# Warm-up products over 32 instead of 128 rows at the head of a four-layer graph network

## What was changed

The warm-up products at TensorE's head read only the first 32 partitions of the tile of ones, as stationary and as moving operand, where they read all 128. Their number (13), their columns (128 and 512), their banks and their place in the program stay. The later calls of `kept_warm` stay as they were.

```diff
+WARM_ROWS = 32
...
             pe.wait_ge(s_strip_set, 1)
             for k in range(4):
-                mm(cols(D3, k), ONER[:, 0:P], ONER[:, 0:P], start=True, stop=True)
+                mm(cols(D3, k), ONER[0:WARM_ROWS, 0:P], ONER[0:WARM_ROWS, 0:P], start=True, stop=True)
             pe.wait_ge(s_pad_set, 1)
 
-            kept_warm(7)
-            kept_warm(2, K[1])
+            for out in (D3,) * 7 + (K[1],) * 2:
+                mm(out[:, :], ONER[0:WARM_ROWS, 0:P], ONER[0:WARM_ROWS, :], start=True, stop=True)
             first_conv(0, 0)
             messages(0, 0)
```

## The program it belongs to

```python
x = layernorm(x + L0(x, adj))   # convolutions, distances, messages, gated update
x = layernorm(x + L1(x, adj))   # attention: sigmoid(q k^T * scale) * adj, normalised by degree
x = layernorm(x + L2(x, adj))   # hyperbolic: expmap0(adj @ logmap0(x))
x = layernorm(x + L3(x, adj))   # D^-1/2 (adj + I) D^-1/2 (x W^T + b), relu

def L0(x, adj):
    h = relu(bn1(conv1d(x, conv1_w)))              # one tap
    x_conv = relu(bn2(conv1d(h, conv2_w)) + x)     # 17 taps
    s = x @ w_se.T + b_se
    A = exp(-squared_distances(s)) * adj
    msg = relu(x @ w_msg.T + b_msg)
    return gru([x_conv, A @ msg], x)
```

## Where the time went without the edit

| | |
|---|---|
| time, median of 3 runs | 106.19 us (106.02 to 106.23) |
| the profiled execution | 107.26 us; span of its slowest core 105.2 us |
| spans of the 8 cores | 103.2 to 105.2 us |
| TensorE busy (matmuls) | 96.8 us, 92% of the span |
| VectorE, ScalarE, GpSimd busy | 75.4, 59.0, 43.4 us |
| share of the last-ending chain | TensorE 66%, VectorE 15%, DMA 6%, ScalarE 5% |
| DMA | 5.72 MB, nearly all of it in the first fifth of the span |

### Its profile

One profiled execution on the slowest core, in us unless ns is written; L12 is line 12 of the kernel. 1 busy time (PEld: TensorE's weight loads), 2 busy tenths in 40 slices (PEclk: granted clock), 3 DMA queues, 4 the chain that ended last, 5 costly groups with the idle time before them and its releaser, 6 DMA issues.

```text
span 105.2 us, 1878 instructions; the slowest of 8 cores (103.2 to 105.2 us)
## 1 busy us (share of the span) xinstructions
PE 96.8 (92%) x573; PEld 78.3 (74%) x573; DVE 75.4 (72%) x268; ACT 59.0 (56%) x137; POOL 43.4 (41%) x80
## 2 busy tenths in 40 slices
PE   6996999999999999999979999999999989999810
PEld 5785899988579976678844556579799969889700
DVE  3243899989809820588689973477999699899991
ACT  4116879867615135345664664497380587549830
POOL 7610000000999901304431476365500198991551
PEclk9999999999999999999999999999999999999995
DMA  2689999500000000000000000000000000000033
GB/s 78 115 221 362 307 323 334 200 0 0 0 0 9 0 0 0 0 0 0 0 3 0 0 3 6 0 0 0 0 0 3 6 0 0 0 0 0 3 100 100
DMA packets 3757, 5.72 MB, mean 54 GB/s; under 512 B 290, under 2 KB 1828, under 8 KB 3748
## 3 DMA queue, kind: packets, MB, share of 16 engines
q1 hardware_dynamic: 3748, 5.61, 17.3%
HBM read 5.09 MB, written 0.52 MB: 53 GB/s over the span
## 4 chain that ended last, share of the span: by engine, by line
PE 66%; DVE 15%; DMA 6%; ACT 5%; issue 2%; POOL 1%; SPq 1%; POOLq 1%; ACTq 0%; DVEq 0%
PE PS_CONV L1233 12%; PE PS_D L1227 11%; PE PS_D L1328 7%; DMA X_IN<-in_xT 6%; PE PS_K L1233 5%; PE PS_K L1227 3%; PE PS_K L1424 3%; DVE A L904 2%; DVE LATE L924 2%; PE PS_CONV L1251 2%; PE PS_K L1402 2%; PE PS_D L1296 2%; PE PS_K L1462 2%; PE PS_D L1251 2%; PE PS_D L1244 2%
## 5 line engine op out<-in xcount | busy, mean ns | idle before, releaser
L388 POOL TENSOR_TENSOR WL<-LATE,WH 128x1152 fp32r<-128x1152 f32 x1 | 3.2, 3242 | 20.8 <-ACT WH L503 20.8
L1233 PE MATMUL PS_CONV<-H1H,WH 128*128 128x256 f32 x36 | 11.5, 319 | 0.0
L399 POOL TENSOR_TENSOR SD<-MV,POW 128x2 f32<-128x2 f32 x8 | 6.0, 759 | 11.6 <-DVE MV L799 11.5
L1233 PE MATMUL PS_CONV<-H1L,WH 128*128 128x256 f32 x36 | 10.1, 282 | 0.0
L1233 PE MATMUL PS_CONV<-H1H,WL 128*128 128x256 f32 x36 | 10.1, 282 | 0.0
L904 DVE TENSOR_TENSOR A<-A,ADJ 128x512 f32<-128x512 f32 x8 | 7.1, 895 | 3.7 <-ACT A L583 3.7
L1240 PE MATMUL PS_D<-ONER 128*128 128x512 f32 x23 | 8.0, 484 | 0.0
L1328 PE MATMUL PS_D<-A,MSG 128*128 128x512 f32 x16 | 7.8, 592 | 0.0
L1233 PEld LDWEIGHTS PS_CONV<-H1H,WH 128*128 128x128 f32 x36 | 6.8, 189 | 1.3 <-issue 0.7
L1233 PEld LDWEIGHTS PS_CONV<-H1L,WH 128*128 128x128 f32 x36 | 6.8, 188 | 0.8 <-issue 0.7
L1233 PEld LDWEIGHTS PS_CONV<-H1H,WL 128*128 128x128 f32 x36 | 6.8, 189 | 0.0
(11 more groups left out here) (249 smaller groups left out, 314.3 us busy)
## 6 DMA issues: line engine op xcount, KB each, us to landing
ADJ<-in_adjT SPq DMA_DIRECT2D x2, 1024.0 KB, 12.4
LATE<-in_even SPq DMA_DIRECT2D x1, 576.0 KB, 7.7
LATE<-in_gates SPq DMA_DIRECT2D x1, 576.0 KB, 12.1
LATE<-in_odd SPq DMA_DIRECT2D x2, 256.0 KB, 6.6
out<-OUT SPq DMA_DIRECT2D x3, 128.0 KB, 1.8
X_IN<-in_xT SPq DMA_DIRECT2D x2, 128.0 KB, 3.8
X_IN<-in_xT SPq DMA_DIRECT2D x1, 256.0 KB, 6.7
WF<-in_plain SPq DMA_DIRECT2D x1, 256.0 KB, 11.4
```

What stands on the lines that cost most here:

```text
L388: Q.tensor_tensor(WL[:, S_IH:S_ALL], W_GATES, WH[:, S_IH:S_ALL].bitcast(F32), ALU.subtract).then_inc(rest_gates, 1)
L399: Q.tensor_tensor(SD[g][:, layer, 1, of_half(half)], MV[g][:, layer, 2, of_half(half)], POW[:, 1, 0:2], ALU.pow).then_inc(ev[f"ln{layer}_r ...
L1233: last = mm(out, w[:, at_col + k * P:at_col + (k + 1) * P], h[:, k:k + PH], start=(k == 0 and i == 0), stop=(k == count - 1 and i == 2))
```

## Measured

The edit cost 1.8% of the run time.

With the change the kernel takes 108.44 us (median, 108.28 to 109.56) against 106.21 us before; the ratio is 1.0175, with a 95% interval of 1.0117 to 1.0232. It is slower, by 1.2 to 2.3%. Executions in which some cores stay at a granted clock near 0.82, or that are over 1.5% above the fastest of the same kernel, are left out of every ratio here.

What follows compares the result with a forecast made beforehand. The prediction took TensorE's head as the bound, where only the clock could matter: 106.2 us + 0 for the products + about 1.4 for the later rise = 107.6 us, range 106.0 to 108.3.

Steps and rivals of the forecast that it cites:

- The products themselves cost the same time: Warm-up products at TensorE's head: columns and count stay, so their own time should change by 0 us.
- The clock follows the rows at work: TensorE's head: if the clock follows working rows, now a quarter of the array's, its rise comes later.
- The rise comes one step of 2.8 us later: TensorE's clock on core 2 rises at 10.3 us, not 7.5; 1.4 to 2.0 us lost, about 1.4 in the sum.
- A core that waits for its x loses less: Cores waiting at TensorE's head for x, 0.91 us on core 2, lose less than 1.4 to 2.0 us.
- A delay at the head counts in full: TensorE's head to the end: core 2 starts summed taps at 12.91 instead of 12.05 us, ends at 105.2 instead of 104.3.
- The strongest way to the other side: TensorE's clock rises by busy time alone, whatever rows work; time stays 106.2 us; within 0.2% had chance 0.37.

## Looking back

### Why the prediction was right in direction and short in size

The main cause of the outcome: the warm-up products over 32 rows did not raise TensorE's clock. The cores went on at 1.2 GHz, the lower of its two levels, until 9.2 to 11.7 us instead of 4.5 to 7.2 us, in a stretch where TensorE has no slack. Leaving all 13 products out gave 108.16 us and rises at 8.7 to 11.7 us, against 108.44 us with them over 32 rows and 106.21 us with them over 128, so at 32 rows they buy nothing that these runs can show.

- *The products themselves cost the same time.* Right: nine of 512 columns take 3.29 and 1.05 us over 32 rows, to the digit what they take over 128 on a core at 1.2 GHz. The Trainium skill says the same of a single product of 32 rows ("TensorE: Matmul & The Clock Gate", Why this matters for your kernels); the trace agrees.
- *The clock follows the rows at work.* Right, and shown from three sides. Four 32-row products side by side on the four row strips brought the time back (ratio 1.0002, 0.9978 to 1.0027), with no warm-up product over 32 rows. With 128-row products whose stationary tile was zero in 96 rows the clock rose at 5.0 to 7.9 us in two runs, so it is the span of the rows and not the non-zero arithmetic. And TensorE was busy without a gap in either kernel from 1.0 to 5.4 us, so busy time alone was not enough. How the rise depends on the number of rows is open: over 64 rows three of eight cores rose at 8.6 to 8.7 us and the others at 9.9 to 11.2 us. The Trainium skill ("TensorE: Matmul & The Clock Gate", What's actually happening) says the gate follows how busy the engine has been of late; if busy is time with a product running, it was as busy here as before and did not rise, so the measurement decides.
- *The rise comes one step of 2.8 us later, 10.3 instead of 7.5 us on core 2, and that loses 1.4 us of work.* This is the step that was mis-sized. The 2.8 us was the distance between a late and an early core of the kernel before, and both ends were read too late: the late one rose at 6.8 us and not 7.5, as its eight message products of 1.20 us show, the early one at 4.5 us and not 4.7, so the distance is 2.3 us. Nor is the delay of that size. The late core rose at 11.7 us after the change, 5.0 us later, and the latest of the eight moved from 7.2 to 11.7 us. The head of 5 us did not count for less; as far as these runs show it did not count at all, and the rise was left to the real products from 5.96 us on. The price shows on two late cores that never wait for x. From the first message product to the first summed tap (the start of the 17-tap convolutions) core 3 took 5.51 us before (6.48 to 11.99 us) and core 2 took 7.51 us after (6.77 to 14.28 us): 2.0 us, against 1.4 us in the sum. With no mechanism behind the 2.8 us, it is luck that its half came within 0.6 us of that.
- *A core that waits for its x loses less.* Right for core 2, and no help: its 0.91 us of waiting vanished, and its summed taps came only 1.37 us later (14.28 against 12.91 us). But the time is that of the slowest core, and in executions at the median (106.2 and 108.4 us) the slowest span went from 104.4 to 106.6 us, all of the 2.2 us.
- *A delay at the head counts in full.* Right to the digit: from the first summed tap to the end it takes 92.2 to 92.3 us on all eight cores, before and after. Nothing behind 14 us changed.
- *Not foreseen: the way out of the 32-row products.* The first convolution's weights, which were loaded from 5.64 us on under the last 128-row product, are loaded only from 5.96 us on, 0.08 us before the end of the last 32-row product. The message products of a cold core start at 6.77 instead of 6.48 us, 0.29 us of the loss.
- *The strongest way to the other side, that busy time alone raises the clock and nothing moves,* is refuted: TensorE was as busy, and the time rose by 2.2 us.

The forecast was 107.6 us in 106.0 to 108.3. The median of 108.44 us is a little over the range; the ratio times 106.21 us (108.07 us) is inside it. With 2.0 us for the clock and 0.3 us for the switch the sum would have been 108.5 us.

### What to carry to other kernels

In this kernel the clock rose early only with warm-up products that spanned all 128 rows, or with four of 32 rows side by side; zeros in 96 rows of their stationary tile did not prevent it. Read TensorE's level from the length of one known shape (256 columns: 0.41 or 0.28 us in this kernel) and on every core, for the profile's clock row said 1.00 at either level. With eight cores the slowest sets the time, and after the change that was one whose clock rose last, so a warm-up has to hold on the latest core, not on most.

### What was not expected of the hardware

A weight load for a 128-row product started late under a running 32-row one, where it starts early under a 128-row one. The last warm-up product ends at 6.04 us in both kernels; the load starts 0.40 us ahead of that end before the change and 0.08 us ahead of it after. The weight loads of core 2, before the change and then after it, the latter behind the VectorE instruction that makes its weights' companion WL:

```profile
5.64 0.29 PEld L1227 LDWEIGHTS PS_CONV<-XH,WH 128*128 128x128 f32 x1 [0.32 <-DVE WL L739]
```

```profile
5.14 0.34 DVE L740 TENSOR_TENSOR WL<-FIRST,WH 128x172 fp32r<-128x172 f32 x1
...
5.96 0.29 PEld L1228 LDWEIGHTS PS_CONV<-XH,WH 128*128 128x128 f32 x1 [0.65 <-DVE WL L740]
```

The profile puts the load's wait down to VectorE in both, but after the change VectorE had ended at 5.48 us, 0.48 us before the load, so that was not what held it. The Trainium skill ("TensorE: Matmul & The Clock Gate", The mechanism) lists weight loads as overlapping running products only when their row groups differ, and also lets the engine pull a load ahead when it goes to the background weight buffer. The first line is a load under a product of the same 128 rows, so the trace does not agree with the former; whether the load went to that buffer no run shows. And one 32-row product at the end of an otherwise full-height warm-up put two of eight cores at 106.2 to 106.3 us in an execution where the other six took 103.5 to 104.0 us. Such a small dent was expected to cost 0.1 to 0.3 us.
